# Softmax denominators of a cross-attention kernel: reciprocals taken from PSUM and spread with a shuffle in place of a matmul

## The chip, the cores and the metric

The kernel runs on one core of one Trainium2 chip. The metric is the time of one execution in microseconds (us), the median of three runs. The profile is of one execution of its own.

## The reference

A gated block with two halves, for 8 batches of 56 tokens of width 128. The first half is cross-attention over 1500 keys a batch, with 16 heads of width 8:

```python
q = (layernorm(x) @ w_q.T).reshape(B, T_q, 16, 8)
k = (ctx @ w_k.T).reshape(B, T_kv, 16, 8)
v = (ctx @ w_v.T).reshape(B, T_kv, 16, 8)
attn = softmax(einsum('bqhd,bkhd->bhqk', q, k) * 8 ** -0.5)
x = x + tanh(g_xattn) * (einsum('bhqk,bkhd->bqhd', attn, v).reshape(B, T_q, 128) @ w_o.T)
```

The second half is a mixture of 8 experts on the normalised x (softmax router, the two best, gated by an exact gelu), added to x with another tanh gate. It is computed in the last quarter of the kernel's time, and the change leaves its work as it is.

## The kernel before

The attention is cut into 16 units: a unit is half of the heads (8) of one batch. Units 0 to 11 run in a hardware loop with four units in a body; units 12 and 13 are the same code written out; the last two, 14 and 15, have their own order. For a unit the kernel needs

- the maximum of the scores of each query and head: twelve products of 112 rows by 512 keys (`max_scores`, L988), each reduced by VectorE (`take_max`, L707). They are made one unit ahead. Three PSUM banks (`max_ps`) take turns for them, and `next_bank(turn)` lets TensorE write a bank once `max_taken` says that its content of three turns ago has been read;
- the negated maxima, split into two parts (`negate_max`, L713 to L717), transposed by TensorE (`transpose_max`, L1015), and written by VectorE as extra rows of the stationary operand (`max_rows`, L726), so that the scores come out of TensorE less their maximum. The first score pair of a unit waits for these rows (`begin`);
- the scores, twelve tiles of 128 keys, a pair of matmuls each (`scores`, L968) in three banks; ScalarE takes the exponential of each tile (L520), and TensorE's fourth score pair waits for the first tile's exponential, and so on;
- the attended values (`attend`, L1006) in two runs of six tiles, 24 small matmuls and 48 passes a run, into one half of the bank `o_ps`. The two halves of the bank alternate between units. Beside the 16 value columns of each pair of heads stands a column of ones, so row 16 of each 32 partitions of `o_ps` is the sum of the exponentials, the denominator;
- the division by the denominators. ScalarE copies the half bank to `o_sb` (`o_copy`, L528); in the next unit TensorE multiplies a selector, `den_sel`, with `o_sb`, which lays each denominator on all 32 partitions of its quarter (`denominators`, L1022), in a `max_ps` bank; VectorE takes the reciprocal from there (`invert`, L733); GpSimd multiplies (`normalise`, L403);
- three "jobs" for later batches: projections of keys or values (`project`, L943 and L949).

Each engine runs its own list in order, and semaphores tie the lists. TensorE's order in one unit (`attention`, L1107) before the change is: maxima products 3 to 8 interleaved with scores 0 to 5, job 0, denominators of the unit before, attend run 0 ("attend 0"), job 1, maxima products 9 to 11 and, for the unit after, 0 to 2 interleaved with scores 6 to 11, job 2, the transposition, attend run 1. VectorE's order (`attention`, L775) follows it. Unit 14 is `last_but_one` on VectorE and written out on TensorE; the last unit's own normalisation is made by VectorE (L818), ahead of the output projection (`project_out`, L1137) of the last tokens. `x_rest` (L812) is a split of the normalised tokens that VectorE makes just before.

Of the kernel before, what the change touches and what calls it, by code (L numbers as in the profile page):

```python
# [14 lines left out]
NR = 4  # L15
RT = TOK // NR
KT = -(-TK // 128)
# [7 lines left out]
NP, PC = 8, 2 * TQ  # L25
# [7 lines left out]
NU = 2 * B  # L33
RUN = 6
RUNS = KT // RUN
DEN, LATER, ROWS_BANK = 6, 10, 1
LAST_RUNS = [(0, 4), (4, 9), (9, KT)]
PV_ALL = RUNS * (NU - 1) + len(LAST_RUNS)
FIRST_EXP = 3
FIRST_NORM = 3  # L40
UM = NCH * HP
AHEAD = 3
RING = UM + 3
RING0 = UM + AHEAD
TAIL = 10
# [21 lines left out]
def flamingo_block(nc, x, ctxT, g_attn, g_ffn, wqT, wkT, wvT, wo, gwT, guT, dnT, out):  # L67
# [3 lines left out]
    with ExitStack() as stack:  # L71
        def sb(name, shape, dt=f32):
            return stack.enter_context(nc.sbuf_tensor(name, shape, dt))
# [19 lines left out]
        o_sb = sb("o_sb", [128, 2 * PC])  # L93
# [23 lines left out]
        head_mask = sb("head_mask", [128, 4])  # L117
        den_sel = sb("den_sel", [128, 128])
        row_mask = sb("row_mask", [ROWS, NP])
# [71 lines left out]
        rows_done = sem("rows_done")  # L191
        o_saved, o_norm_ready = map(sem, ("o_saved", "o_norm_ready"))
        ln_step, tanh_ready = map(sem, ("ln_step", "tanh_ready"))
        wo_done, x1_ready = map(sem, ("wo_done", "x1_ready"))
# [23 lines left out]
        def ring(u, k):  # L218

            return RING0 + RING * u + k  # L220
# [88 lines left out]
        def _(pool):  # L309
            steps = [0]  # L310

            def serial(ins):

                steps[0] += 1
                ins.then_inc(pool_step, 1)
                pool.wait_ge(pool_step, steps[0])
# [34 lines left out]
            serial(nc.gpsimd.memset(den_sel[:, :], 0.0))  # L351
            sel = den_sel[:, :].rearrange("k (j m) -> k j m", j=4)
            serial(nc.gpsimd.affine_select(out=sel, in_=sel, compare_op=ALU.not_equal, fill=1.0,
                                           base=-16, pattern=[[-32, 4], [0, 32]], channel_multiplier=1))

            serial(nc.gpsimd.memset(before[:, :, :], 1.0))
# [40 lines left out]

            def normalise(i, par, h, turn=RING + DEN):

                u = unit(i, par, h)  # L400
                half = "p (s c) -> p s c"
                pool.wait_ge(max_taken, ring(u, turn) + 1)
# [51 lines left out]
            split_weights(DOWN, 0, 4)  # L454
            normalise(3, 1, 0, TAIL)
            pool.wait_ge(var_ready, 3)
# [31 lines left out]
        def _(act):  # L488
# [33 lines left out]

            def o_copy(i, par, h, attended=None):

                u = unit(i, par, h)
                act.wait_ge(o_norm_ready, u + FIRST_NORM - 1)
                act.wait_ge(pv_done, RUNS * (u + 1) if attended is None else attended)
                nc.scalar.activation(o_sb[:, PC * h:PC * h + PC], o_ps[:, PC * h:PC * h + PC], ACT.Copy  # L528
                                     ).then_inc(o_saved, 1)
# [72 lines left out]
            nc.scalar.activation(x_high[:, 0:OWN], early_xT_ps[:, 0:OWN], ACT.Copy).then_inc(xT_saved, 1)  # L602
            o_copy(3, 1, 1, PV_ALL)

# [58 lines left out]
        def _(dve):  # L663
# [64 lines left out]

            def invert(u, h, turn, bank):

                dve.wait_ge(o_norm_ready, u + FIRST_NORM - 1)
                dve.wait_ge(max_done, turn + 1)
                nc.vector.reciprocal(inv_den[:, PC * h:PC * h + PC], max_ps[:, bank, 0:PC]).then_inc(max_taken, 1)  # L733

# [3 lines left out]
            nc.vector.memset(ctx_sb[:, 1, TK:KPAD], 0.0).then_inc(o_norm_ready, FIRST_NORM - 1)  # L738
            nc.vector.memset(o_sb[:, PC:2 * PC], 1.0).then_inc(o_saved, 1)

# [26 lines left out]
            for n in range(UM):  # L767
                take_max(n, n % 3, n, first=True)
            negate_max(0, UM)
            take_max(UM, 0, 0)  # L770
# [4 lines left out]
            def attention(i, par, h):  # L775

                u = unit(i, par, h)
                for n in range(RUN):
                    take_max(ring(u, n), n % 3, AHEAD + n)
                invert(u - 1, 1 - h, ring(u, DEN), DEN % 3)  # L780
                for n in range(RUN + AHEAD, UM):
                    take_max(ring(u, n - 2), (n - 2) % 3, n)
                negate_max(u + 1, ring(u, LATER))
                for n in range(AHEAD):
                    take_max(ring(u, LATER + n), (LATER + n) % 3, n, turns=3 if n == AHEAD - 1 else 1)
                max_rows(u + 1, ROWS_BANK, *ahead(i, par, h, 1)[1:])

            def last_but_one(u):

                for n in range(DEN):  # L790
                    take_max(ring(u, n), n % 3, AHEAD + n)
                invert(u - 1, 1, ring(u, DEN), DEN % 3)
                for n in range(DEN + 1, TAIL):
# [12 lines left out]
            dve.wait_ge(tanh_ready, 1)  # L806
            attended(2, 0, NR - 1, lambda: invert(NU - 2, 0, ring(NU - 2, TAIL), 0))
# [7 lines left out]
            x_rest(0, OWN, 3)  # L815
            invert(NU - 1, 1, ring(NU - 2, TAIL + 1), 1)
            dve.wait_ge(max_taken, ring(NU - 2, TAIL + 1) + 1)
            nc.vector.tensor_tensor(o_norm[:, NR - 1, 2:4, 1, :], o_sb[:, PC:2 * PC].rearrange("p (s c) -> p s c", s=2),  # L818
                                    inv_den[:, PC:2 * PC].rearrange("p (s c) -> p s c", s=2), ALU.mult
# [120 lines left out]
        def _(pe):  # L940
# [32 lines left out]
            def next_bank(turn):  # L973

                pe.wait_ge(max_taken, turn - 2)
# [16 lines left out]
            def attend(i, par, h, q, runs=None):  # L992

                u = unit(i, par, h)
                first, end = runs[q] if runs else (RUN * q, RUN * q + RUN)
                if q == 0 and h == 0:
                    pe.wait_ge(v_saved, NCH * (batch(i, par) + 1))
# [14 lines left out]
            def transpose_max(v, turn, bank):  # L1012
# [4 lines left out]
                                 ident[0:PC, 0:PC], start=True, stop=True).then_inc(rows_done, 1)  # L1017

            def denominators(u, h, turn, bank):
                pe.wait_ge(o_saved, u + 2)  # L1020
                next_bank(turn)
                nc.tensor.matmul(max_ps[:, bank, 0:PC], den_sel[:, :], o_sb[:, PC * h:PC * h + PC], start=True, stop=True  # L1022
                                 ).then_inc(max_done, 1)

# [82 lines left out]
            def attention(i, par, h, job=project):  # L1107
# [10 lines left out]
                job(i, par, h, 0)  # L1118
                denominators(u - 1, 1 - h, ring(u, DEN), DEN % 3)
                attend(i, par, h, 0)  # L1120
                job(i, par, h, 1)
                for n in range(RUN + AHEAD, UM):
                    max_scores(*u1, n, ring(u, n - 2), (n - 2) % 3)
                    scores(i, par, h, n - AHEAD)
                for n in range(AHEAD - 1):
                    max_scores(*u2, n, ring(u, LATER + n), (LATER + n) % 3)
                    scores(i, par, h, KT - AHEAD + n)
                scores(i, par, h, KT - 1)
# [37 lines left out]

            def last_max(n, turn):
                max_scores(3, 1, 1, n, ring(NU - 2, turn), turn % 3)

            def keep_warm(times, bank=o_ps):  # L1170

                for _ in range(times):
                    nc.tensor.matmul(bank[:, 0:128], den_sel[:, :], den_sel[:, :], start=True, stop=True)

            for t in range(RUN):
                last_max(AHEAD + t, t)
                last_scores(0, t, t + 1)
            denominators(NU - 3, 1, ring(NU - 2, RUN), RUN % 3)
            for t in range(RUN, 8):
# [7 lines left out]
            attend(3, 1, 0, 1)  # L1187
            last_scores(1, 0, 5)
            denominators(NU - 2, 0, ring(NU - 2, TAIL), 0)
            last_scores(1, 5, 8)  # L1190
            attend(3, 1, 1, 0, LAST_RUNS)
# [4 lines left out]
            attend(3, 1, 1, 2, LAST_RUNS)  # L1196
            denominators(NU - 1, 1, ring(NU - 2, TAIL + 1), 1)

# [4 lines left out]

            keep_warm(2)
            pe.wait_ge(xT_saved, 2)
            pe.wait_ge(ffn_loaded, 16 * (1 + 2 * E))
            pe.wait_ge(max_taken, ring(NU - 2, TAIL) + 1)
            route(0, NR - 1)
# [164 lines left out]
```

## Time and profile before

| | |
|---|---|
| median of 3 runs | 282.91 us (282.52 to 283.2) |
| the profiled execution | 283.05 us, span 281.3 us |
| granted TensorE clock, mean | 1.000 of full speed |
| busy, share of the span | TensorE 96%, VectorE 77%, ScalarE 64%, GpSimd 35% |

The span runs from the first to the last instruction. Matmuls are pipelined, and a busy TensorE is not one at its peak. In rows of the profile PE is a matmul, PEld a weight load, DVE is VectorE, ACT ScalarE, POOL GpSimd; L707 is line 707 of the kernel. The chain is the work that ended last, followed back from the last instruction, at each step to what released it or to the instruction before it on its engine.

### The profile page before, as it was taken

The numbers are of one execution on the slowest core, as the hardware profiler recorded it, in microseconds if no ns is written. First come the engines' busy times: TensorE is split into PE (matmuls) and PEld (weight loads), VectorE is DVE, ScalarE is ACT, GpSimd is POOL, SyncE is SP. The second block draws the span as 40 slices with busy tenths as digits, with TensorE's granted clock in tenths as the row PEclk, the third lists the DMA queues.
The fourth block names the chain that finished last, engine by engine and source line by source line (L and its number), as shares of the span: only waits on it lengthen the run. The fifth ranks groups of instructions, "written<-read, shape, count | busy, mean of one in ns | idle before, by whom it ended". The sixth has DMA issues, their size and how long they took to land.

```text
span 281.3 us, 8027 instructions
## 1 busy us (share of the span) xinstructions
PE 271.1 (96%) x2823; PEld 220.3 (78%) x2823; DVE 216.3 (77%) x426; ACT 178.9 (64%) x370; POOL 98.2 (35%) x114
## 2 busy tenths in 40 slices
PE   7989999999999999999999998998989999999994
PEld 3466878878878878887887887886878889999962
DVE  4679797797967978779788797788467888888771
ACT  2637776687666777678667775466718877776500
POOL 3588932232062042133205201022430855554200
PEclk9999999999999999999999999999999999999999
DMA  7397965963990990694396199300000000000001
GB/s 246 109 204 202 209 139 162 236 157 83 229 236 7 259 251 38 172 238 138 103 253 192 27 220 281 141 0 2 2 2 0 1 0 0 0 1 0 2 0 33
DMA packets 9924, 32.19 MB, mean 114 GB/s; under 512 B 2576, under 2 KB 3088, under 8 KB 9904
## 3 DMA queue, kind: packets, MB, share of 16 engines
q1 hardware_dynamic: 9472, 31.60, 44.2%
q10 hardware_dynamic: 432, 0.33, 0.4%
q8 instruction: 12, 0.20, 0.3%
q14 instruction: 8, 0.07, 0.1%
HBM read 13.26 MB, written 0.23 MB: 48 GB/s over the span
## 4 chain that ended last, share of the span: by engine, by line
PE 87%; DVE 4%; ACT 4%; issue 2%; DMA 1%; SPq 0%; POOL 0%; DVEq 0%; ACTq 0%
PE max_ps L988 16%; PE score_ps L968 15%; PE o_ps L1006 14%; PE misc_ps L949 8%; PE misc_ps L943 5%; PE score_ps L1211 3%; PE score_ps L1212 2%; PE score_ps L1213 2%; PE o_ps L1313 2%; PE misc_ps L1052 2%; PE o_ps L1211 2%; PE o_ps L1212 2%; PE o_ps L1213 2%; DVE part_max L707 2%; PE score_ps L943 2%
## 5 line engine op out<-in xcount | busy, mean ns | idle before, releaser
L707 DVE TENSOR_REDUCE part_max<-max_ps 112x1 f32<-112x512 f32 (+1 forms) x192 | 117.9, 670 | 31.2 <-PE max_ps L988 29.4
L520 ACT ACTIVATE probs<-score_ps 128x448 f32<-128x448 f32 x188 | 88.0, 547 | 13.2 <-PE score_ps L968 13.0
L988 PE MATMUL max_ps<-kx,qx 96*112 96x512 f32 (+1 forms) x192 | 79.7, 421 | 1.1 <-DVE qx L240 0.5
L968 PEld LDWEIGHTS score_ps<-qx,kx 104*128 104x128 f32 x376 | 63.8, 188 | 9.1 <-issue 3.2
L968 PE MATMUL score_ps<-qx,kx 104*128 104x224 f32 x376 | 67.6, 276 | 0.0
L1006 PE MATMUL o_ps<-probs,v_sb 128*32 128x112 f32 (+1 forms) x1536 | 44.4, 261 | 0.8 <-ACT probs L520 0.8
L988 PEld LDWEIGHTS max_ps<-kx,qx 96*112 96x112 f32 x192 | 33.7, 176 | 7.0 <-issue 4.6
L1006 PEld LDWEIGHTS o_ps<-probs,v_sb 128*32 128x32 f32 (+1 forms) x1536 | 36.7, 110 | 3.0 <-ACT probs L520 1.0
L368 POOL TENSOR_TENSOR k_low<-k_full,k_high 128x512 fp32r<-128x512 f32 (+1 forms) x21 | 26.3, 1253 | 32.4 <-ACT k_full L502 32.1
L403 POOL TENSOR_TENSOR o_norm<-o_sb,inv_den 128x112 f32 (+1 forms) x15 | 6.6, 440 | 76.6 <-DVE inv_den L733 76.6
L514 ACT ACTIVATE v_sb<-misc_ps 128x512 f32<-128x512 f32 x24 | 14.4, 601 | 28.0 <-PE misc_ps L949 28.0
L949 PE MATMUL misc_ps<-wv_sb,ctx_sb 128*128 128x128 f32 x192 | 27.0, 283 | 0.4 <-ACT v_sb L514 0.2
L949 PEld LDWEIGHTS misc_ps<-wv_sb,ctx_sb 128*128 128x128 f32 x192 | 23.9, 191 | 3.8 <-issue 2.4
L430 POOL TENSOR_TENSOR kx<-gu_sb,kx 128x512 fp32r<-128x512 f32 x16 | 21.1, 1331 | 8.9 <-ACT kx L608 8.5
L612 ACT ACTIVATE v_sb<-score_ps 128x448 f32<-128x448 f32 x29 | 15.5, 548 | 5.4 <-PE score_ps L1213 5.0
L943 PE MATMUL misc_ps<-ctx_sb,wk_sb 128*128 128x512 f32 (+1 forms) x36 | 18.0, 581 | 0.0
L898 DVE TENSOR_TENSOR kx<-probs,kx 128x448 fp32r<-128x448 f32 x24 | 17.4, 765 | 0.0
L240 POOL TENSOR_TENSOR qx<-q_parts,head_mask 96x448 fp32r<-96x448 f32 x15 | 13.9, 931 | 7.9 <-PE score_ps L968 7.0
L733 DVE RECIPROCAL inv_den<-max_ps 128x112 f32<-128x112 f32 x17 | 14.6, 857 | 2.1 <-PE max_ps L1022 1.7
L634 ACT ACTIVATE kx<-probs 128x448 fp32r<-128x448 f32 x24 | 13.7, 578 | 3.3 <-DVE probs L893 2.8
L499 ACT ACTIVATE k_high<-misc_ps 128x512 fp32r<-128x512 f32 (+1 forms) x18 | 10.6, 588 | 5.4 <-PE misc_ps L943 5.4
L528 ACT ACTIVATE o_sb<-o_ps 128x112 f32<-128x112 f32 x16 | 4.2, 264 | 13.6 <-PE o_ps L1006 13.6
(192 smaller groups left out, 381.8 us busy)
## 6 DMA issues: line engine op xcount, KB each, us to landing
kx<-k_high SPq DMA_DIRECT2D x60, 187.5 KB, 5.4
kx<-k_low SPq DMA_DIRECT2D x30, 187.5 KB, 5.2
ctx_sb<-in_ctxT SPq DMA_DIRECT2D x7, 750.0 KB, 5.7
gu_sb<-in_guT SPq DMA_DIRECT2D x8, 512.0 KB, 5.6
dn_sb<-in_dnT SPq DMA_DIRECT2D x8, 256.0 KB, 5.8
ctx_sb<-in_ctxT SPq DMA_DIRECT2D x2, 256.0 KB, 4.0
kx<-k_high SPq DMA_DIRECT2D x4, 123.5 KB, 2.3
kx<-k_high SPq DMA_DIRECT2D x4, 64.0 KB, 2.0
```

What stands on the lines that cost most here:

```text
L368: nc.gpsimd.tensor_tensor(k_low[:, par, start:start + size], k_full[:, start:start + size], k_high[:, par, start:start + size].bitcast(f32 ...
L430: nc.gpsimd.tensor_tensor(weight_parts[:, kind, par, 1, :], weights_of(kind, e), weight_parts[:, kind, par, 0, :].bitcast(f32), ALU.subtra ...
L520: nc.scalar.activation(probs[:, (KT * h + t) % 8, :], bank[:, 0:SC // 2], ACT.Exp, scale=SCALE).then_inc(exp_done, 1)
L612: nc.scalar.activation(gelu_sb[:, par, j, :], banks[j % len(banks)][:, 0:TOK], ACT.Gelu).then_inc(gelu_ready, 1)
L707: nc.vector.reduce_max(part_max[:, p, c:c + 1], max_ps[0:PC, bank, 0:size], AX.X).then_inc(max_taken, turns)
L733: nc.vector.reciprocal(inv_den[:, PC * h:PC * h + PC], max_ps[:, bank, 0:PC]).then_inc(max_taken, 1)
L898: nc.vector.tensor_tensor(hact_parts[:, j, 1, :], hact[:, j, :], hact_parts[:, j, 0, :].bitcast(f32), ALU.subtract).then_inc(hact_ready, 1)
L943: nc.tensor.matmul(bank[:, 0:size], wk_sb[:, :], ctx_sb[:, par, start:start + size], start=True, stop=True).then_inc(k_done, 1)
L949: last = nc.tensor.matmul(misc_ps[:, 128 * k:128 * k + 128], ctx_sb[:, par, 128 * t:128 * t + 128], wv_sb[:, :], start=True, stop=True)
L968: last = nc.tensor.matmul(bank[0:m, GC * g:GC * g + GC], kx[0:KR, 2 * par + h, g, 128 * t:128 * t + m], qx[0:KR, par, 2 * h + g, :], start ...
L988: nc.tensor.matmul(max_ps[0:PC, bank, 0:size], qx[0:MR, par, 2 * h + p // 2, PC * (p % 2):PC * (p % 2) + PC], kx[0:MR, slot, p // 2, start ...
L1006: last = nc.tensor.matmul(o_ps[32 * j:32 * j + 32, PC * h:PC * h + PC], v_sb[0:m, par, t, VP * p:VP * p + 32], probs[0:m, (KT * h + t) % 8 ...
```

## The change

The selector and its product are taken away. VectorE takes the reciprocal of the whole half bank `o_ps` into `inv_den`, and then a 32-lane shuffle in place, with lane 16 as the source of all 32, lays the reciprocal of the denominator on every partition of its quarter. The reciprocal stands after a unit's fourth maximum in place of after its sixth; the shuffle stands behind the seventh. Attend run 0 waits until ScalarE has copied the unit before (`o_saved`) and VectorE has taken its reciprocal (`den_taken`), as the two halves share a bank. The turn of `max_ps` that the denominators had goes to a product for maxima: product 9 moves ahead of attend run 0, with two counts of `max_done` and `max_taken` where a turn is left out. In the second half of a unit the scores then run one place earlier against the products. At the end ScalarE's copy of the last unit falls away, and VectorE multiplies out of `o_ps`. The memset that stood for unit -1 moves from `o_sb` to `o_ps`, among the first maxima.

```diff
-            def invert(u, h, turn, bank):
+            def reciprocals(u, h, done=None):
                 dve.wait_ge(o_norm_ready, u + FIRST_NORM - 1)
-                dve.wait_ge(max_done, turn + 1)
-                nc.vector.reciprocal(inv_den[:, PC * h:PC * h + PC], max_ps[:, bank, 0:PC]).then_inc(max_taken, 1)
+                if done is None:
+                    dve.wait_ge(o_saved, u + 2)
+                else:
+                    dve.wait_ge(pv_done, done)
+                nc.vector.reciprocal(inv_den[:, PC * h:PC * h + PC], o_ps[:, PC * h:PC * h + PC]).then_inc(den_taken, 1)
+
+            def spread_inverse(u, h):
+
+                half = inv_den[:, PC * h:PC * h + PC]
+                nc.vector.stream_shuffle(half, half, [DEN_ROW] * 32).then_inc(inv_ready, 1)
...
                 take_max(n, n % 3, n, first=True)
+                if n == 7:
+                    dve.wait_ge(q_full_saved, 1)
+                    nc.vector.memset(o_ps[:, PC:2 * PC], 1.0).then_inc(o_saved, 1)
...
-                for n in range(RUN):
+                for n in range(MID):
                     take_max(ring(u, n), n % 3, AHEAD + n)
-                invert(u - 1, 1 - h, ring(u, DEN), DEN % 3)
-                for n in range(RUN + AHEAD, UM):
+                reciprocals(u - 1, 1 - h)
+                for n in range(MID, RUN):
+                    take_max(ring(u, n), n % 3, AHEAD + n)
+                dve.wait_ge(den_taken, u + 1)
+                take_max(ring(u, SEVENTH), SEVENTH % 3, AHEAD + RUN, turns=2)
+                spread_inverse(u - 1, 1 - h)
+                for n in range(AHEAD + RUN + 1, UM):
                     take_max(ring(u, n - 2), (n - 2) % 3, n)
...
-            invert(NU - 1, 1, ring(NU - 2, TAIL + 1), 1)
-            dve.wait_ge(max_taken, ring(NU - 2, TAIL + 1) + 1)
-            nc.vector.tensor_tensor(o_norm[:, NR - 1, 2:4, 1, :], o_sb[:, PC:2 * PC].rearrange("p (s c) -> p s c", s=2),
+            reciprocals(NU - 1, 1, PV_ALL)
+            dve.wait_ge(den_taken, NU + 1)
+            spread_inverse(NU - 1, 1)
+            dve.wait_ge(inv_ready, NU + 1)
+            nc.vector.tensor_tensor(o_norm[:, NR - 1, 2:4, 1, :], o_ps[:, PC:2 * PC].rearrange("p (s c) -> p s c", s=2),
                                     inv_den[:, PC:2 * PC].rearrange("p (s c) -> p s c", s=2), ALU.mult
...
+                if q == 0:
+                    pe.wait_ge(o_saved, u + 1)
+                    pe.wait_ge(den_taken, u + 1)
...
-            def denominators(u, h, turn, bank):
-                pe.wait_ge(o_saved, u + 2)
-                next_bank(turn)
-                nc.tensor.matmul(max_ps[:, bank, 0:PC], den_sel[:, :], o_sb[:, PC * h:PC * h + PC], start=True, stop=True
-                                 ).then_inc(max_done, 1)
...
                 job(i, par, h, 0)
-                denominators(u - 1, 1 - h, ring(u, DEN), DEN % 3)
+                max_scores(*u1, AHEAD + RUN, ring(u, SEVENTH), SEVENTH % 3, turns=2)
                 attend(i, par, h, 0)
                 job(i, par, h, 1)
-                for n in range(RUN + AHEAD, UM):
+                for n in range(AHEAD + RUN + 1, UM):
                     max_scores(*u1, n, ring(u, n - 2), (n - 2) % 3)
-                    scores(i, par, h, n - AHEAD)
+                    scores(i, par, h, n - AHEAD - 1)
                 for n in range(AHEAD - 1):
                     max_scores(*u2, n, ring(u, LATER + n), (LATER + n) % 3)
-                    scores(i, par, h, KT - AHEAD + n)
+                    scores(i, par, h, KT - AHEAD - 1 + n)
+                scores(i, par, h, KT - 2)
                 scores(i, par, h, KT - 1)
                 max_scores(*u2, AHEAD - 1, ring(u, LATER + AHEAD - 1), (LATER + AHEAD - 1) % 3, turns=3)
                 job(i, par, h, 2)
```

Unit 14 (`last_but_one`) is changed in the same way: four maxima, the reciprocal, two maxima, the shuffle, three maxima. `normalise` now waits for `o_saved` and `inv_ready`, and `keep_warm` multiplies the identity where it multiplied the selector.

## Rows read from the trace of the kernel before

**Rows 1.** The page: granted clock by slice (tenths), the chain's shares.

```profile
PEclk9999999999999999999999999999999999999999
...
PE 87%; DVE 4%; ACT 4%; issue 2%; DMA 1%; SPq 0%; POOL 0%; DVEq 0%; ACTq 0%
```

**Rows 2.** The chain in order of time, 98 to 124 us: start, length, what.

```profile
99.59 1.29 PE o_ps L1006 x48
...
101.96 0.23 PE max_ps L988
...
103.74 0.31 PE max_ps L988
104.05 0.43 PE score_ps L968 x4
...
107.06 0.41 PE max_ps L988
107.47 0.44 PE score_ps L968 x2
...
111.15 1.29 PE o_ps L1006 x48
```

**Rows 3.** VectorE's timeline, 98 to 111 us: start, length, instruction, [idle before].

```profile
102.23 1.85 DVE L707 TENSOR_REDUCE part_max<-max_ps 112x1 f32<-112x512 f32 x3 [1.75 <-PE max_ps L988]
...
104.80 1.85 DVE L707 TENSOR_REDUCE part_max<-max_ps 112x1 f32<-112x512 f32 x3
106.68 0.62 DVE L726 TENSOR_TENSOR qx<-max_ps,pair_mask 8x448 fp32r<-8x448 f32 x1
107.51 3.68 DVE L707 TENSOR_REDUCE part_max<-max_ps 112x1 f32<-112x512 f32 x6 [0.21 <-PE max_ps L988]
```

**Rows 4.** The weight loads' timeline, 98 to 111 us.

```profile
106.98 0.17 PEld L988 LDWEIGHTS max_ps<-kx,qx 96*112 96x112 f32 x1 [0.17 <-issue]
107.42 0.30 PEld L968 LDWEIGHTS score_ps<-qx,kx 104*128 104x128 f32 x2 [0.27 <-issue]
```

**Rows 5.** ScalarE's timeline, 98 to 111 us.

```profile
102.50 2.79 ACT L520 ACTIVATE probs<-score_ps 128x448 f32<-128x448 f32 x6
...
107.14 0.26 ACT L528 ACTIVATE o_sb<-o_ps 128x112 f32<-128x112 f32 x1 [0.46 <-PE o_ps L1006]
```

**Rows 6.** The chain in order of time, 168 to 215 us.

```profile
168.86 0.21 PE max_ps L1022 x2
...
188.46 3.05 DVE part_max L707 x5
...
191.56 0.48 PE max_ps L988
...
193.35 1.29 PE o_ps L1006 x48
...
206.09 0.87 DVE inv_den L733
...
206.98 0.29 DVE o_norm L818
...
207.31 1.14 PE misc_ps L1137 x8
```

**Rows 7.** VectorE's timeline, 0 to 32 us.

```profile
1.55 0.15 DVE L739 MEMSET o_sb<- 128x112 f32 x1
...
20.01 3.26 DVE L707 TENSOR_REDUCE part_max<-max_ps 112x1 f32<-112x476 f32 x5 [0.60 <-PE max_ps L988]
```

**Rows 8.** VectorE's timeline, 198 to 215 us.

```profile
204.87 0.99 DVE L812 TENSOR_TENSOR kx<-xnT,kx 128x336 fp32r<-128x336 f32 x1 [3.21 <-ACT kx L602]
```

**Rows 9.** The page's costliest groups: count | busy, mean ns | idle before.

```profile
L707 DVE TENSOR_REDUCE part_max<-max_ps 112x1 f32<-112x512 f32 (+1 forms) x192 | 117.9, 670 | 31.2 <-PE max_ps L988 29.4
...
L403 POOL TENSOR_TENSOR o_norm<-o_sb,inv_den 128x112 f32 (+1 forms) x15 | 6.6, 440 | 76.6 <-DVE inv_den L733 76.6
...
L733 DVE RECIPROCAL inv_den<-max_ps 128x112 f32<-128x112 f32 x17 | 14.6, 857 | 2.1 <-PE max_ps L1022 1.7
```

More of the change, by code:

```diff
@@ L35 @@
 RUNS = KT // RUN
-DEN, LATER, ROWS_BANK = 6, 10, 1
+MID, SEVENTH, LATER, ROWS_BANK = 4, 6, 10, 1
+DEN_ROW = 16
 LAST_RUNS = [(0, 4), (4, 9), (9, KT)]
@@ L117, in flamingo_block @@
         head_mask = sb("head_mask", [128, 4])
-        den_sel = sb("den_sel", [128, 128])
         row_mask = sb("row_mask", [ROWS, NP])
@@ L192, in flamingo_block @@
         o_saved, o_norm_ready = map(sem, ("o_saved", "o_norm_ready"))
+        den_taken, inv_ready = map(sem, ("den_taken", "inv_ready"))
         ln_step, tanh_ready = map(sem, ("ln_step", "tanh_ready"))
@@ L349, in _ @@
                                                fill=1.0, base=-r, pattern=[[-1, HP]], channel_multiplier=1))
[L351 to L354, printed above, removed]
             serial(nc.gpsimd.memset(before[:, :, :], 1.0))
@@ L396, in _, with normalise @@
             serial(nc.gpsimd.memset(combT[:, :].bitcast(f32), 0.0))
-            def normalise(i, par, h, turn=RING + DEN):
+            def normalise(i, par, h):
                 u = unit(i, par, h)
                 half = "p (s c) -> p s c"
-                pool.wait_ge(max_taken, ring(u, turn) + 1)
+                pool.wait_ge(o_saved, u + 2)
+                pool.wait_ge(inv_ready, u + 2)
                 nc.gpsimd.tensor_tensor(o_norm[:, i, 2 * h:2 * h + 2, par, :],
@@ L454, in _ @@
             split_weights(DOWN, 0, 4)
-            normalise(3, 1, 0, TAIL)
+            normalise(3, 1, 0)
             pool.wait_ge(var_ready, 3)
@@ L521, in exp_tile, with o_copy @@
                                      ACT.Exp, scale=SCALE).then_inc(exp_done, 1)
-            def o_copy(i, par, h, attended=None):
+            def o_copy(i, par, h):
                 u = unit(i, par, h)
                 act.wait_ge(o_norm_ready, u + FIRST_NORM - 1)
-                act.wait_ge(pv_done, RUNS * (u + 1) if attended is None else attended)
+                act.wait_ge(pv_done, RUNS * (u + 1))
                 nc.scalar.activation(o_sb[:, PC * h:PC * h + PC], o_ps[:, PC * h:PC * h + PC], ACT.Copy
@@ L602, in _ @@
             nc.scalar.activation(x_high[:, 0:OWN], early_xT_ps[:, 0:OWN], ACT.Copy).then_inc(xT_saved, 1)
-            o_copy(3, 1, 1, PV_ALL)
             def weights_copy(kind, e, par):
@@ L738, in _ @@
             nc.vector.memset(ctx_sb[:, 1, TK:KPAD], 0.0).then_inc(o_norm_ready, FIRST_NORM - 1)
-            nc.vector.memset(o_sb[:, PC:2 * PC], 1.0).then_inc(o_saved, 1)
             values = v_sb[:, :, :, 0:VP * NP].rearrange("k a t (p c) -> k (a t) p c", p=NP)
@@ L788, in last_but_one @@
             def last_but_one(u):
-                for n in range(DEN):
+                for n in range(MID):
                     take_max(ring(u, n), n % 3, AHEAD + n)
-                invert(u - 1, 1, ring(u, DEN), DEN % 3)
-                for n in range(DEN + 1, TAIL):
+                reciprocals(u - 1, 1)
+                dve.wait_ge(den_taken, u + 1)
+                for n in range(MID, RUN):
+                    take_max(ring(u, n), n % 3, AHEAD + n, turns=2 if n == RUN - 1 else 1)
+                spread_inverse(u - 1, 1)
+                for n in range(RUN + 1, TAIL):
                     take_max(ring(u, n), n % 3, AHEAD + n - 1)
@@ L806, in _, with inverse_before @@
             dve.wait_ge(tanh_ready, 1)
-            attended(2, 0, NR - 1, lambda: invert(NU - 2, 0, ring(NU - 2, TAIL), 0))
+            def inverse_before():
+                reciprocals(NU - 2, 0)
+                dve.wait_ge(den_taken, NU)
+                spread_inverse(NU - 2, 0)
+            attended(2, 0, NR - 1, inverse_before)
             nc.vector.memset(zeros.bitcast(f32), 0.0).then_inc(zeros_ready, 1)
@@ L1165, in last_scores, with last_max, keep_warm @@
                     scores(3, 1, h, t, last_banks if h else None)
-            def last_max(n, turn):
-                max_scores(3, 1, 1, n, ring(NU - 2, turn), turn % 3)
-            def keep_warm(times, bank=o_ps):
+            def last_max(n, turn, turns=1):
+                max_scores(3, 1, 1, n, ring(NU - 2, turn), turn % 3, turns=turns)
+            def keep_warm(times, bank):
                 for _ in range(times):
-                    nc.tensor.matmul(bank[:, 0:128], den_sel[:, :], den_sel[:, :], start=True, stop=True)
+                    nc.tensor.matmul(bank[:, 0:128], ident[:, :], ident[:, :], start=True, stop=True)
             for t in range(RUN):
-                last_max(AHEAD + t, t)
+                last_max(AHEAD + t, t, 2 if t == RUN - 1 else 1)
                 last_scores(0, t, t + 1)
-            denominators(NU - 3, 1, ring(NU - 2, RUN), RUN % 3)
             for t in range(RUN, 8):
@@ L1187, in _ @@
             attend(3, 1, 0, 1)
-            last_scores(1, 0, 5)
-            denominators(NU - 2, 0, ring(NU - 2, TAIL), 0)
-            last_scores(1, 5, 8)
+            last_scores(1, 0, 8)
             attend(3, 1, 1, 0, LAST_RUNS)
@@ L1196, in _ @@
             attend(3, 1, 1, 2, LAST_RUNS)
-            denominators(NU - 1, 1, ring(NU - 2, TAIL + 1), 1)
             def route(first, end):
@@ L1202, in route @@
                                      start=True, stop=True).then_inc(logits_done, 1)
-            keep_warm(2)
+            keep_warm(2, max_ps[:, 0, :])
             pe.wait_ge(xT_saved, 2)
             pe.wait_ge(ffn_loaded, 16 * (1 + 2 * E))
-            pe.wait_ge(max_taken, ring(NU - 2, TAIL) + 1)
+            pe.wait_ge(max_taken, ring(NU - 2, TAIL))
             route(0, NR - 1)
```

## The prediction

> **What bounds the kernel.** I read the page first: TensorE carries 87% of the chain of work that ended last, and its clock is granted in full in every slice [rows 1]. So the chain in order of time comes next, over one loop unit [rows 2]. From one first attend of a unit (99.59) to the next (111.15) is 11.56 us, and every piece between them is TensorE's: its columns are what a unit costs. Two pieces are too long. The first score pair behind the boundary between two units takes 0.44 (107.47), where two inside a stretch take 0.43 (104.05), 0.22 each; the product ahead of it takes 0.41 instead of 0.23. VectorE's timeline [rows 3] offers a reason: from 102.23 it works without a break through three maxima, the negation, three maxima and the rows of maxima until 107.30, and the score pair's weights load at 107.42 [rows 4], just behind. Earlier, ahead of 102.23, it had stood idle for 1.75. So VectorE is short of time in the second half of a unit, and has time to spare in the first, around attend 0.
>
> **The change, part by part.** I count in one loop unit, then times 14 (twelve in the loop, two written out), then the ends. The base is the profiled execution's 283.05 us (a span of 281.3 and 1.75 around it), 0.14 above the median of 282.91.
>
> *First half.* The denominators' product is gone: 0.21 on the chain [rows 6]. The seventh product for maxima takes its place: 0.23 [rows 2]. TensorE's columns there stay as they were. The reciprocal costs 0.86 as before, and it read PSUM before too, but it moves ahead of the fifth maximum, and attend 0 now waits for it. Counted from the load of the unit's first product (106.98, [rows 4]): the first maximum starts 0.53 later, four take 4 x 0.61 = 2.45 (six take 3.68, [rows 3]), the reciprocal ends at 0.53 + 2.45 + 0.86 = 3.84 and a hop of 0.02 more; with 0.12 from VectorE's end to a weight load (107.30 to 107.42) attend 0 could begin at 3.98. TensorE by itself would be there at 111.15 - 0.22 (the boundary's wait, below) + 0.02 - 106.98 = 3.97. The two arrive together, and there are three waits more to take in order, so I put 0.10 of new stall here (0 to 0.20). Queued behind attend 0 on TensorE is all of the unit's second half: this stall is paid in full. ScalarE's copy, which the reciprocal waits for, runs at 107.14 for 0.26 [rows 5], over two microseconds earlier, and costs nothing. The fifth and sixth maximum come 0.86 later; the products that want their banks now stand behind attend 0 and the projection, over two microseconds of TensorE, which hides it. Without that cover it would be the 0.86.
>
> *The shuffle.* No row shows one. The least is the memset of the same 128x112, 0.15 [rows 7]; the most the reciprocal, 0.86. Nearest in kind is VectorE's elementwise product of 128x112, 0.29 [rows 6]; I take 0.28. In a loop unit it runs behind the seventh maximum in what was the idle 1.75; that maximum takes 0.61 of it, so 1.1 is left and even 0.86 is covered. GpSimd's normalisation comes about 0.9 later (one maximum and the shuffle); it stood idle 76.6 us in all for that input [rows 9], and what it makes is asked for two units later. The Trainium skill (VectorE: DVE Perf Modes, The perf-mode tier table) gives a shuffle one element a cycle, about 2400 ns for 2048; with that page's 150 cycles of fixed cost an estimate for 112 is 0.27, and the sum by it is the same.
>
> *Second half.* TensorE has one product less, -0.23. VectorE has one maximum less and is 0.61 earlier everywhere, so the 0.08 that a later product loses to a bank not yet free (0.31 against 0.23, at 103.74 [rows 2]) goes too. But the last scores now crowd on three banks. ScalarE's six exponentials start at 102.50 and need 2.79 [rows 5]: 0.45 apart, 0.54 long, so the third ends at 103.94. The last score pair, whose bank that frees, is the second half of the 0.43 at 104.05, so 104.27; it would come 0.31 earlier, at 103.96, and with a hop it waits: +0.09 (0 to 0.2). Sum -0.22 (-0.11 to -0.31).
>
> *The boundary.* The rows of maxima end 0.61 earlier and TensorE gets there only about 0.2 earlier: the score pair's extra 0.22 goes (0 to 0.22, as the profile writes "issue" for its late load). The product's extra I leave in: VectorE is not what it waits for.
>
> A unit: -0.22 - 0.22 + 0.10 = -0.34; times 14, -4.8. The ends of it are -0.11 (nothing at the boundary, which also takes the stall at attend 0 away) and -0.53.
>
> *The last unit but one.* Here VectorE sets the pace: five maxima on the chain, 3.05, and then a product for the bank they free, at 191.56 [rows 6]. The reciprocal now comes ahead of the fifth, so that product starts 0.87 later, at 192.43. The next one waits for the sixth maximum, 0.61 on, at 193.04; from there 0.48 + 0.22 + 0.23 to attend at 193.97, against 193.35. So +0.6 (0.3 to 0.9 with the shuffle's bounds), which the exponentials behind it carry on.
>
> *The start and the end.* A memset of o_ps goes among five maxima that run on end, 3.26 [rows 7]: +0.15 (0 to 0.2). In the last unit another denominators' product goes, -0.21. At the very end the copy, the product and the reciprocal ran until 206.96; now only the reciprocal and the shuffle remain, but VectorE is held by x_low's rest until 205.86 (204.87 and 0.99, [rows 8]): 205.86 + 0.86 + 0.28 + 0.29 and hops of 0.1 give 207.4, where the output projection began at 207.31 [rows 6]. That is nothing (0.4 of gain if the rest is short). The selector's two GpSimd instructions are worth nothing: GpSimd has 0% of the chain. Together +0.55.
>
> Sum: -4.8 + 0.55 = -4.25, so 278.8 us.
>
> **Rivals.** *The boundary stays* (0.17). If waits with loop-dependent values cost the 0.27 of "issue" ahead of that load by themselves, the 0.22 remains, attend 0 then comes after the reciprocal anyway, and a unit gives 0.22: -3.1 + 0.55, 280.5 us. Against it: the load follows the end of the rows of maxima by only 0.12.
>
> *All hidden* (0.08). No stall at attend 0, none at the exponentials, -0.53 a unit and 0.4 at the end: 283.05 - 7.4 + 0.15 = 275.8 us.
>
> *The maxima no longer overlap* (0.03). They start 0.61 apart [rows 3] though one lasts 0.67 on average [rows 9], so each starts before the last has ended. If the new waits on VectorE ended that, four would end 4 x 0.06 = 0.23 later, and attend 0 with them: -0.11 a unit, -1.5 + 0.55, 282.1 us. The Trainium skill (VectorE: DVE Perf Modes, The DRAIN you can't avoid) says that a flush follows each vector instruction before the next starts, and excepts one that isn't held; the rows agree with the exception, 0.61 against 0.67.
>
> *The reciprocal is late* (0.06, slower). It now reads all of o_ps, sums of values beside denominators, and no longer one denominator copied over its rows. Should that take longer, each us is a us of attend 0 in every unit. It decides from 0.30 a unit on (4.25 / 14), a reciprocal of 1.16. At half as long again, 1.29, it adds 0.43 x 14 = 6.0: 284.8 us. For it speaks only that no row shows such data; against it, 857 ns on average over 17 executions [rows 9] and 0.87 on the chain for the last of them.
>
> **The numbers.** The forecast has the remaining 0.66. About 0.2%, 0.57 us, is what a measurement of this kernel can tell from no change. The range, 277.0 to 281.2, takes in the first rival and most of the forecast's own bounds, and leaves out the other three. Faster: 0.66 + 0.17 + 0.08 + 0.03, less 0.05 for low ends that add up, is 0.89; the same 0.05; slower 0.06.
>
> **What would show it.** A unit of about 11.2 us between first attends. On the chain no denominators, the pair behind the boundary near 0.22, and a small wait of attend 0 for the reciprocal. A shuffle near 0.28 with VectorE still idle behind it for some 0.9. The last unit but one longer by 0.6 up to its first attend. The forecast is wrong if attend 0 waits over 0.3 for the reciprocal, if the crowded scores give back more than the product that left, or if the boundary's pair still takes 0.44.

## The result and the profile after

| | before | after |
|---|---|---|
| median | 282.98 us (282.52 to 283.74, 8 runs) | 282.1 us (280.33 to 286.62, 8 runs) |
| ratio to before | | 0.9954, 95% interval 0.9937 to 0.997 |
| the profiled execution | 283.05, span 281.3 | 280.33, span 278.6 |
| mean granted clock, run by run | | 0.999 in the profiled one, 0.991 to 0.994 in six, 0.97 in the one at 286.62 |

The execution at 286.62 was disturbed, and the ratio and all that follows leave it out; the six others lie between 281.67 and 282.62. The change saves 0.9 us, where 4.25 were forecast. The last row of the table matters most: the profile after the change is of its quickest execution, 1.8 us below the median, and the only one at full clock. So the result has two parts, and I take them in turn: what the change did at full clock (-2.7 us in the profiled execution), and what it did to the clock (+1.8 from there to the median, of which one stretch shows 1.53 below).

The page of the profiled execution after the change shows the clock as before [rows 1], and a chain with VectorE's share up from 4% to 7%:

```profile
PEclk9999999999999999999999999999999999999999
...
PE 82%; DVE 7%; ACT 6%; issue 2%; DMA 1%; SPq 0%; POOL 0%; DVEq 0%; ACTq 0%
```

The chain of after over one unit, from one first attend (98.36) to the next (109.66), answers to [rows 2] (start, length, what):

```profile
98.36 1.29 PE o_ps L1032 x48
...
100.73 0.23 PE max_ps L1011
...
102.31 0.86 PE score_ps L991 x6
103.17 0.22 PE max_ps L1011
103.39 0.86 PE misc_ps L966 x2
...
106.10 0.22 PE score_ps L991 x2
...
107.65 0.32 PE max_ps L1011
...
109.44 0.23 PE max_ps L1011
109.66 1.29 PE o_ps L1032 x48
```

This unit takes 11.30; over ten units the mean fell from 11.59 to 11.37, so 0.22 where 0.34 was forecast. The pair behind the boundary (106.10) is down from 0.44 to 0.22. But three score pairs in a row (102.31) take 0.86, where three of them at 0.22 are 0.66.

VectorE's timeline of after, in the first half of the unit, answers to [rows 3]:

```profile
106.14 2.44 DVE L703 TENSOR_REDUCE part_max<-max_ps 112x1 f32<-112x512 f32 x4 [0.51 <-PE max_ps L1011]
108.50 0.85 DVE L732 RECIPROCAL inv_den<-o_ps 128x112 f32<-128x112 f32 x1
109.27 1.78 DVE L703 TENSOR_REDUCE part_max<-max_ps 112x1 f32<-112x512 f32 x3
110.97 0.01 DVE L737 LOAD_MASK_SELECT inv_den<-inv_den  x1
110.97 0.28 DVE L737 STREAM_SHUFFLE inv_den<-inv_den 128x112 f32<-128x112 f32 x1
112.31 1.25 DVE L703 TENSOR_REDUCE part_max<-max_ps 112x1 f32<-112x512 f32 x2 [1.05 <-PE max_ps L1011]
```

The reciprocal takes 0.85 from PSUM, the shuffle 0.28, and 1.05 of VectorE's idle time is left behind it.

The chain of after in unit 14 answers to [rows 6]:

```profile
185.41 1.37 DVE part_max L703 x3
...
187.77 0.86 DVE inv_den L732
188.63 0.02 issue
188.65 0.70 DVE part_max L703
189.35 0.04 issue
189.40 0.49 PE max_ps L1011
...
190.89 1.28 PE o_ps L1032 x48
...
194.53 1.36 PE o_ps L1032 x48
...
204.47 1.14 PE misc_ps L1158 x8
```

The reciprocal now stands among the maxima that set the pace: from the end of the maxima product ahead of them (185.39) to attend takes 5.50, against 4.91 before (188.44 to 193.35).

The whole span by stretches, with first attends taken from TensorE's timeline (29.93 and 193.28 before, 29.75 and 190.81 after):

| stretch, us | before | after | change | forecast |
|---|---|---|---|---|
| start to the first attend | 29.93 | 29.75 | -0.18 | +0.15 |
| 14 units, to unit 14's attend | 163.35 | 161.06 | -2.29 | -4.8 + 0.6 |
| from there to the output projection | 14.03 | 13.66 | -0.37 | -0.21 |
| the rest | 73.99 | 74.13 | +0.14 | 0 |
| span | 281.3 | 278.6 | -2.7 | -4.25 |

### The profile page after: what moved, and what is told of

Its sections match the earlier page's. It is cut to its first block, busy times and chain, and to the rows that moved or that the text cites. A ratio compares the mean times of both kernels' runs of the same rounds, so it can differ in the third digit from the quotient of the medians.

```text
span 278.6 us, 8033 instructions
## 1 busy us (share of the span) xinstructions
PE 267.5 (96%) x2789; PEld 215.4 (77%) x2789; DVE 218.5 (78%) x460; ACT 178.4 (64%) x369; POOL 97.3 (35%) x112
## 4 chain that ended last, share of the span: by engine, by line
PE 82%; DVE 7%; ACT 6%; issue 2%; DMA 1%; SPq 0%; POOL 0%; DVEq 0%; ACTq 0%
PE max_ps L1011 16%; PE score_ps L991 14%; PE o_ps L1032 14%; PE misc_ps L972 8%; PE misc_ps L966 5%; PE score_ps L1228 3%; ACT probs L517 3%; PE score_ps L1229 3%; PE score_ps L1230 2%; DVE part_max L703 2%; PE o_ps L1330 2%; PE o_ps L1228 2%; PE o_ps L1229 2%; PE misc_ps L1072 2%; PE o_ps L1230 2%
## 5 line engine op out<-in xcount | busy, mean ns | idle before, releaser
L1011 PE MATMUL max_ps<-kx,qx 96*112 96x512 f32 (+1 forms) x192 | 84.3, 445 | 2.3 <-DVE part_max L703 1.3
L1032 PE MATMUL o_ps<-probs,v_sb 128*32 128x112 f32 (+1 forms) x1536 | 45.2, 261 | 0.8 <-ACT probs L517 0.8
L1032 PEld LDWEIGHTS o_ps<-probs,v_sb 128*32 128x32 f32 (+1 forms) x1536 | 37.5, 110 | 8.9 <-ACT probs L517 7.9
L732 DVE RECIPROCAL inv_den<-o_ps 128x112 f32<-128x112 f32 x17 | 14.4, 847 | 0.2 <-ACT o_sb L525 0.2
L916 DVE TENSOR_TENSOR probs<-score_ps,v_sb 128x448 f32<-128x448 f32 x12 | 7.4, 620 | 7.1 <-PE score_ps L1230 7.1
```

Source lines behind the costliest of these rows:

```text
L1011: nc.tensor.matmul(max_ps[0:PC, bank, 0:size], qx[0:MR, par, 2 * h + p // 2, PC * (p % 2):PC * (p % 2) + PC], kx[0:MR, slot, p // 2, start ...
L1032: last = nc.tensor.matmul(o_ps[32 * j:32 * j + 32, PC * h:PC * h + PC], v_sb[0:m, par, t, VP * p:VP * p + 32], probs[0:m, (KT * h + t) % 8 ...
```

## The experiments

All but the first are edits of the changed kernel. They ran on two chips beside the kernel before: 283.36 (21 runs) for the changed kernel again, the repair of unit 14, the last product between the last score pairs and the product behind attend 0; 283.29 (9 runs), on the other chip, for the other four. In those 30 executions the kernel before never had a mean clock below 0.996.

**The changed kernel again, for another profile.**

> The changed kernel again, for its clock. Its profiled execution took 280.3 us at a mean granted clock of 0.999, and most of its other executions 281.7 to 282.6 at 0.991 to 0.994. Theory A: the missing 1.4 us are a stretch at the lower of TensorE's two levels behind the last unit but one, where TensorE now waits 1.33 us in one piece for the reciprocal (189.40). A profile at 0.992 then shows the lower level somewhere between 188 and 215 us and the loop's units unchanged at 11.3 to 11.4 us. Rival B: the lower level lies at the start or in the loop, where the crowded scores wait 0.2 us a unit; then the profile shows it there, and units around it are longer. Rival C: the lower clock is chance of the chip, and the kernel before shows it as often on this chip.

Measured: 282.32 (280.37 to 282.95, 10 runs), ratio 0.9951 (0.9932 to 0.9971). Nine runs are at a clock of 0.988 to 0.993; the tenth, at 0.999, is the one at 280.37. This profile (281.95, clock 0.992) has the clock's fall in it. TensorE's timeline at unit 14, and below it stretches of 1 us: the length, what TensorE, its weight loads, VectorE, ScalarE and GpSimd were busy of it, the granted clock as a share of full speed, and the DMA's share and rate:

```profile
187.91 0.38 PE L991 MATMUL score_ps<-qx,kx 104*128 104x224 f32 x2
189.62 0.49 PE L1011 MATMUL max_ps<-kx,qx 96*112 96x512 f32 x1 [1.33 <-DVE part_max L703]
...
191.42 2.47 PE L1032 MATMUL o_ps<-probs,v_sb 128*32 128x112 f32 x48
```

```profile
190.00:191.00 1.00, 1.00 (x7) 0.92 (x5) 1.00 (x5) 0.54 (x1) 0.42 (x1) 0.76 0.00 0
191.00:192.00 1.00, 1.00 (x17) 0.59 (x20) 0.98 (x2) 0.55 (x1) 0.00 (x0) 0.50 0.06 16
192.00:193.00 1.00, 1.00 (x32) 1.00 (x24) 0.68 (x4) 0.00 (x0) 0.15 (x1) 0.50 0.00 0
193.00:194.00 1.00, 1.00 (x21) 0.67 (x14) 0.00 (x0) 0.00 (x0) 0.92 (x2) 0.53 0.00 0
194.00:195.00 1.00, 1.00 (x8) 0.70 (x8) 0.00 (x0) 0.62 (x2) 0.83 (x1) 1.00 0.00 0
```

TensorE stands idle for 1.33 us in one piece, waiting for a maximum that stands behind the reciprocal. From about 190.5 the clock is at the lower of its two levels, 1.2 of 2.4 GHz (0.76 in the mean of that stretch, then 0.50), and it stays there until about 193.9 (0.53), though the engine is busy all the time. Attend takes 2.47 instead of 1.36; from the product at the wait's end to attend 1 it is 6.66 (189.62 to 196.28) instead of 5.13 (189.40 to 194.53). So this one stretch costs 1.53, and the two spans differ by 1.6. The other stages take what they take in the first profile to within 0.3 us (the first attend at 30.03 instead of 29.75, a unit 11.37 in both). So the fall sits at unit 14 (theory A), not in the start or the loop, and the kernel before shows no such clock in its 21 executions on this chip (against rival C).

**The same wait, filled.** Four products that nobody reads (eight passes) stand in TensorE's order just ahead of the product that waits; what it waits for is left as it was.

```diff
+            keep_warm(4, misc_ps[:, 3 * D:4 * D])
             for t in range(RUN, 8):
                 last_max(AHEAD + t, t + 1)
```

> The changed kernel with four filler products of 128 columns, whose result nobody reads, in TensorE's wait of unit 14, between the sixth and the seventh product for maxima. The wait of 1.33 us stays as long as it was, since VectorE sets its end; four such products take 4 x 0.05 to 0.1 us and fit in. Theory A (the clock falls because TensorE idles there, and costs 1.5 to 1.9 us): the granted clock stays full behind it, a mean of .996 or more, attend takes 1.29 again instead of 2.40, and the time is 280.4 (280.0 to 280.9), 1.9 below the changed kernel's 282.3, though nothing was taken away. Rival (it is the 0.6 us of later products, or chance): the clock still falls, mean .992, and the time is 282.3 or a little more.

Measured: 280.89 (280.3 to 281.38, 5 runs), ratio 0.9905 (0.9892 to 0.9919), clocks 0.997 to 1.0 in every run. TensorE's timeline and stretches of this kernel:

```profile
189.01 1.06 PE L1194 MATMUL misc_ps<-ident 128*128 128x128 f32 x8
190.51 0.49 PE L1011 MATMUL max_ps<-kx,qx 96*112 96x512 f32 x1 [0.44 <-DVE part_max L703]
...
191.92 1.36 PE L1032 MATMUL o_ps<-probs,v_sb 128*32 128x112 f32 x48
```

```profile
191.00:192.00 1.00, 1.00 (x10) 0.69 (x13) 1.00 (x4) 0.73 (x2) 0.43 (x1) 1.00 0.00 0
192.00:194.00 2.00, 2.00 (x54) 1.78 (x54) 1.46 (x5) 0.63 (x2) 0.37 (x1) 1.00 0.03 8
```

The product still comes 4.02 behind the end of the one before the maxima (186.49 to 190.51; 4.01 in the changed kernel), and from it to attend 1 it takes 5.12. VectorE releases the product as late as it did, work was only added, and the kernel is 1.4 us faster than its like on the other chip (0.5% by the ratios, whose intervals do not meet): the idle engine is the cause of the slow stretch. The fillers took 0.89 of the 1.33 (0.44 is left), and not the 0.2 to 0.4 that I expected. The chip is not the reason: a kernel below (the reciprocal one maximum later) has the wait unfilled, ran on the same chip as this one, and two of its four runs are at 0.991 and 0.992. Over all the kernels here, 22 of 38 runs with 1.33 us idle in one piece are at 0.994 or less, and none of the 19 in which that wait is filled or shortened to 0.45. The profiled run of this kernel, 281.38, is its slowest because its first attend starts at 30.79, 1.0 later than in the changed kernel's, though both have the same code there.

**The reciprocal in unit 14 back behind the sixth maximum, the shuffle behind the negation.**

```diff
-                for n in range(MID):
-                    take_max(ring(u, n), n % 3, AHEAD + n)
+                for n in range(RUN):
+                    take_max(ring(u, n), n % 3, AHEAD + n, turns=2 if n == RUN - 1 else 1)
                 reciprocals(u - 1, 1)
                 dve.wait_ge(den_taken, u + 1)
-                for n in range(MID, RUN):
-                    take_max(ring(u, n), n % 3, AHEAD + n, turns=2 if n == RUN - 1 else 1)
-                spread_inverse(u - 1, 1)
                 for n in range(RUN + 1, TAIL):
                     take_max(ring(u, n), n % 3, AHEAD + n - 1)
                 negate_max(u + 1, ring(u, TAIL))
+                spread_inverse(u - 1, 1)
```

> In the last unit but one alone the reciprocal goes back behind the sixth maximum, and the shuffle behind the negation. Theory A: TensorE's wait of 1.33 us goes, attend of that unit starts 0.6 to 0.9 us earlier from the unit's first product (5.50 us in the changed kernel, 4.6 to 4.9 here), and the lower clock goes with it, so that the time is 1.5 to 2.3 us under the changed kernel's median. Rival B or C: the stage gives its 0.6 to 0.9 us, and the clock stays at 0.991 to 0.994 in most executions.

Measured: 279.87 (279.53 to 280.64, 5 runs), ratio 0.9877 (0.9857 to 0.9896), clocks 0.996 to 1.0. From its TensorE timeline:

```profile
188.99 0.49 PE L1009 MATMUL max_ps<-kx,qx 96*112 96x512 f32 x1 [0.44 <-DVE part_max L703]
```

The wait is 0.44 instead of 1.33, attend comes 4.61 behind the product ahead of the maxima (185.87 to 190.48) instead of 5.50, and the clock stays full there (the 0.997 of the profiled run comes from its last 2 us, where TensorE has no work left). Theory A held.

**The last product for maxima between the last two score pairs of a unit.** It gives the exponentials time to free a bank.

```diff
                 scores(i, par, h, KT - 2)
-                scores(i, par, h, KT - 1)
                 max_scores(*u2, AHEAD - 1, ...)
+                scores(i, par, h, KT - 1)
                 job(i, par, h, 2)
```

> The last product for maxima of a unit goes between the last two score pairs, in place of behind them. Theory: the 0.20 us by which three score pairs last longer than 0.66 (0.86 on the chain) is the wait for the third exponential; the product's 0.22 fills it, a unit is 11.35 - 0.15 to 0.2, and the time is 2 to 2.8 us under the changed kernel at the same clock. Rival: the 0.20 is lost elsewhere (VectorE's maxima before the transposition), and the unit stays within 0.05 of 11.35.

Measured: 279.14 (278.97 to 280.15, 5 runs), ratio 0.9858 (0.9837 to 0.9878). Its chain, where the changed kernel has 0.86 and 0.22:

```profile
102.26 0.47 PE score_ps L991 x4
102.73 0.22 PE max_ps L1011
102.94 0.21 PE score_ps L991 x2
103.15 0.87 PE misc_ps L966 x2
...
105.88 0.32 PE score_ps L991 x2
```

From the end of job 1 (100.68) to job 2 (103.15) it is 2.47, against 2.66 in the changed kernel (100.73 to 103.39) and 2.74 before (101.96 to 104.70): the 0.20 that the crowded scores had taken comes back. A part is lost again at the boundary, where the pair now takes 0.32 in some units; the unit's mean is 11.23 against 11.37. So the theory had the mechanism, and too large a size: about full clock the kernel is 1.4 us under the changed one (279.0 against 280.35), where 2 to 2.8 were expected. Its unit 14 still waits for 1.33 us, yet the clocks are 0.998 in three runs and 0.994 in two (the two slowest). So the same wait does not always bring the clock down, and what decides it here stays open.

**The product stays behind attend 0; only the denominators change.**

```diff
+                dve.wait_ge(den_taken, u + 1)
                 for n in range(MID, RUN):
-                    take_max(ring(u, n), n % 3, AHEAD + n)
-                dve.wait_ge(den_taken, u + 1)
-                take_max(ring(u, SEVENTH), SEVENTH % 3, AHEAD + RUN, turns=2)
+                    take_max(ring(u, n), n % 3, AHEAD + n, turns=2 if n == RUN - 1 else 1)
...
                 job(i, par, h, 0)
-                max_scores(*u1, AHEAD + RUN, ring(u, SEVENTH), SEVENTH % 3, turns=2)
                 attend(i, par, h, 0)
                 job(i, par, h, 1)
-                for n in range(AHEAD + RUN + 1, UM):
+                for n in range(AHEAD + RUN, UM):
...
```

> One part alone: the denominators by reciprocal and shuffle, but the seventh product for maxima stays behind attend 0, as before the change. Theory: by the two traces, the product that left gave 0.21 a unit, and the move gave 0.22 at the boundary and about 0.1 in the second half and cost 0.1 in the first half (a bank not yet free) and the product's 0.23. If so the unit is 11.59 - 0.21 = 11.38, near the changed kernel's 11.35, and the time is within 0.5 us of it: the move is worth nothing by itself. Rival: VectorE's second half is what sets the pace, so that without the move nothing is gained, unit 11.55 to 11.6, and the time is that of before plus the 0.6 of unit 14.

Measured: 282.97 (282.52 to 284.35, 12 runs), ratio 0.9989 (0.9974 to 1.0003): no difference that can be told. Its chain, at the boundary and ahead of attend 0:

```profile
107.21 0.43 PE score_ps L990 x2
...
110.67 0.09 issue
110.76 1.25 PE o_ps L1031 x42
```

The boundary's pair keeps its 0.43, and attend 0 waits 0.09 on the chain: the reciprocal ends at 110.53, and attend's first weights load at 110.75. A unit is 11.53 in the mean over ten, 11.50 in most. Of the product's 0.21 only 0.06 to 0.09 a unit shows (11.59 before), and the boundary's 0.22 belongs to the moved product. So my theory (11.38, the move worth nothing) was wrong, and the rival nearly right. Three of these twelve runs are at a clock of 0.993, the profiled one among them: unit 14's wait (1.34) is in this kernel too, and attend behind it takes 2.47.

**The reciprocal one maximum later in the loop's units,** to see how near attend 0 it ends.

```diff
-                for n in range(MID):
+                for n in range(RUN - 1):
                     take_max(ring(u, n), n % 3, AHEAD + n)
                 reciprocals(u - 1, 1 - h)
-                for n in range(MID, RUN):
+                for n in range(RUN - 1, RUN):
                     take_max(ring(u, n), n % 3, AHEAD + n)
```

> The changed kernel with the loop units' reciprocal one maximum later, behind the fifth instead of the fourth (the last unit but one as it was). It prices how near to attend 0 the reciprocal really ends. By the trace of the changed kernel it ends 0.25 to 0.3 before attend 0 would have to wait: 0.61 later it costs 0.3 to 0.36 in each of 13 units, so 4 to 4.7 us: 286 to 287 against 282.3, a unit of 11.7. By the forecast's sum (the two arrive together) all of the 0.61 is paid: 7.9 us, 290. If the reciprocal has more room than the trace shows: no change.

Measured: 287.92 (287.12 to 289.05, 4 runs), ratio 1.0176 (1.0151 to 1.0201). The two runs at a clock of 0.999 took 287.12 and 287.35; the two at 0.991 and 0.992 took 288.49 and 289.05, with unit 14's wait of 1.33 as in the changed kernel. Its chain, VectorE's timeline and the weight loads:

```profile
101.04 0.23 PE max_ps L1011
101.26 0.42 issue
101.69 1.36 PE o_ps L1032 x48
```

```profile
100.65 0.85 DVE L732 RECIPROCAL inv_den<-o_ps 128x112 f32<-128x112 f32 x1
```

```profile
101.68 1.12 PEld L1032 LDWEIGHTS o_ps<-probs,v_sb 128*32 128x32 f32 x48 [1.06 <-ACT probs L517]
```

Here attend 0 surely waits for the reciprocal, and its load comes 0.18 behind the reciprocal's end (100.65 + 0.85 = 101.50). In the changed kernel it comes 0.24 behind (109.59, and 108.50 + 0.85 = 109.35). So the margin there is some 0.06, and of 0.61 of delay 0.55 should be paid: the unit rose from 11.37 to 11.91, 0.54, and 13 units make 7.0, which is 287.3 from the 280.35 of full clock. My expectation of 0.25 to 0.3 of margin fell; the forecast's "the two arrive together" was right.

**Both repairs together.** The edits of the two kernels above.

> The changed kernel with both repairs: the last product for maxima between the last two score pairs, and in the last unit but one the reciprocal back behind the sixth maximum. If the two act on separate stretches, they add up at full clock: 280.35 - 0.135 x 12 or 13 (the spaced order, 1.6 to 1.75, less what the two first score pairs of a unit gave back: 1.2 as measured, 279.14 against 280.35) - 0.9 x (5.50 - 4.61 in unit 14, of which 0.5 came through to the end, 279.87 against 280.35) = 278.2 to 278.7, clock .996 or more in every run. If the slower clock is a matter of how much TensorE stands idle there and not of the reciprocal, it may still fall now and then, and those runs come 1.5 later.

Measured: 277.83 (277.62 to 278.74, 5 runs), ratio 0.9808 (0.9794 to 0.9821), clocks 0.997 to 1.0 in every run. Its chain in unit 14 has the short wait:

```profile
184.69 3.06 DVE part_max L703 x5
187.74 0.04 issue
187.79 0.49 PE max_ps L1009
```

With the next one it is the fastest kernel here, 5.5 us below the one before on the same chip and a little better than expected.

**Both repairs and two filler products in what is left of the wait.**

```diff
+            keep_warm(2, misc_ps[:, 3 * D:4 * D])
             for t in range(RUN, 8):
```

> Both repairs, and two filler products in what is left of the wait in the last unit but one. If the clock of the version with both repairs is full anyway, this gives nothing: within 0.3 us of it. If that version's clock still falls in some executions, this takes those away: all runs at .996 or more, 278.2 to 278.7.

Measured: 277.95 (277.51 to 278.57, 4 runs), ratio 0.9809 (0.979 to 0.9828), clocks 0.998 to 1.0. Where the clock does not fall, filling the wait gives nothing.

## Why the prediction was wrong

It said 278.8, 277.0 to 281.2, and 282.1 came: the right sign, 0.9 us outside the range. At full clock the changed kernel took 280.33 and 280.37, inside the range, so the clock is what took it out. None of the three signs that the prediction gave for being wrong came: attend 0 does not wait for over 0.3, the boundary's pair takes 0.22, and the crowded scores give back 0.20 of the product's 0.23. By its own steps:

- **What failed first: the clock was taken as given.** "Its clock is granted in full in every slice" is true of [rows 1], and of the first profile after. The prediction carried it past *the last unit but one*, where it sized the later product rightly, +0.6 (5.50 less 4.91 is 0.59), and asked only what stands behind that product. It did not ask what TensorE does in the meantime. Before the change the maxima products, scores and the denominators' product kept it busy for 0.94 or more of every us of that stretch (186 to 196, by stretches of 1 us); after it the engine is idle for 1.33 us in one piece, and in 15 of 17 runs of the changed kernel the mean clock was 0.988 to 0.994. The stretch behind the wait then costs 1.53, most of the 1.8 us between the median and the run at full clock. The filled wait shows the cause. The Trainium skill (TensorE: Matmul & The Clock Gate, HAM oscillation — how this bites in real kernels) tells of matmul bursts that each start at half clock since the engine idled in a wait ahead of them, and of an order of work that keeps it busy instead. The runs agree that a wait can bring the lower clock (0.50 of full) and that work in its place keeps it away, and differ in one point: here the burst starts at full clock (189.62) and falls to half within it (about 190.5).
- **Second half, -0.22 forecast, -0.08 measured.** The product that left gave its 0.23 and the bank's wait its 0.08 (all products there take 0.21 to 0.24), but the term for the exponentials was mis-sized: 0.09 forecast, 0.20 measured (0.86 less three pairs of 0.22). The mechanism was right: the last pair's weights load 0.05 behind the end of the third exponential. The term set the pair itself against that end, and not the load ahead of it: from the load to the end of the pair it is 0.45 (102.72 to 103.17). Rows of ScalarE and of the weight loads in the changed kernel:

```profile
102.11 0.56 ACT L517 ACTIVATE probs<-score_ps 128x448 f32<-128x448 f32 x1
```

```profile
102.72 0.24 PEld L991 LDWEIGHTS score_ps<-qx,kx 104*92 104x92 f32 x2
```

0.14 a unit over 14 units is 2.0 us, more than the 1.53 by which the profiled run misses the forecast. Moving one product between the last pairs gave it back in the half where it was lost.
- **First half: right in size, partly for another reason.** The reciprocal and TensorE do arrive together, with some 0.06 to spare. The forecast's 0.10 is there (3.34 from the end of the boundary's pair, 106.32, to attend 0, where it was 3.24 before, 107.91 to 111.15), but the chain puts it on a product whose bank is not yet read, 0.32 at 107.65, since TensorE comes 0.22 earlier to a VectorE that does not. This is read from the chain and was not tried by itself; either would have held attend 0 to within 0.06.
- **The boundary, right:** 0.22 instead of 0.44. The kernel with the product behind attend 0 keeps 0.43, so the move is what pays, as the step said.
- **The shuffle, right:** 0.28, with 1.05 of idle time left behind it, and the reciprocal is no slower from `o_ps` (847 ns on average, 857 before, [rows 9]). No rival that hung on these came.
- **Start and end:** the memset's 0.15 does not show (-0.18 to the first attend, but that moves by up to 1.0 between profiles with the same start). The stretch from unit 14's attend to the projection gave 0.37 instead of 0.21, and that it came near is luck. The denominators' product that left the last unit gave nothing: from attend 1 of unit 14 to the last attend it is 6.31 (194.53 to 200.84), and was 6.32 (197.00 to 203.32); the chain goes through ScalarE's exponentials there (5.35 of it). The end, put at nothing, gave the 0.36 (from there to the projection 3.63, before 3.99), because the rest that holds VectorE took 0.63 where [rows 8] has 0.99. The prediction had named that case, "0.4 of gain if the rest is short"; why it is shorter no run shows.

```profile
202.40 0.63 DVE L833 TENSOR_TENSOR kx<-xnT,kx 128x336 fp32r<-128x336 f32 x1 [3.95 <-ACT kx L599]
```

None of the rivals named the clock. *The maxima no longer overlap* would have given 282.1, and the agreement is chance: three maxima still take 1.78 (109.27).

## What to carry to other kernels

When a change lets TensorE stand idle longer in one piece, price the work behind the wait at both clock levels, even if the profile before shows full clock everywhere: here 1.33 us idle cost 1.5 us more in most executions of the changed kernel. Look at the granted clock of every run before reading the profile of one of them, as that one may be the exception. And where work is taken out between two uses of a bank, count what else had been using the gap: the product that left the second half had been giving the exponentials time.

## What the runs showed of the hardware

- The clock did not fall in the wait but behind it: still full at the restart (189.62) and at the lower level from about 190.5 to 193.9, while the engine was busy. In the profile of the kernel with the product behind attend 0 the restart is at 191.46, and the lower level lasts from about 192.7 to 196.2. Half-speed attend takes 2.47 us against 1.36.
- The same 1.33 us wait, at the same place, came with a mean clock of 0.994 or less in 15 of 17 runs of the changed kernel, two of five of one (0.994) that differed only in the order of one product and a score pair, three of twelve with the product behind attend 0, and two of four with the later reciprocal. What decides it in an execution stays open.
- The weights of attend 0 load 0.18 behind the end of the reciprocal they wait for, where the rows of maxima were followed by a load in 0.12 (107.30 to 107.42, [rows 4]).
- The start to the first attend moves between 29.75 and 30.79 in profiles of kernels whose start is the same.
